# A Mamba block and an expert layer on Trainium2: 24 transposes of zeros ahead of the last sums of each iteration

## The chip, the cores and the metric

One core of a Trainium2 chip runs the whole program. The metric is the device time of one execution in microseconds; for the kernel before it is the median of three runs. Engines are named as the profile names them: PE is TensorE's matmuls, PEld its weight loads, DVE VectorE, ACT ScalarE, POOL GpSimd, and SP the engine that issues the DMAs.

## What is computed

The input x has 16 sequences of 256 tokens with 128 features. A small table made from a conditioning input gives every sequence a shift, a scale and a gate for each of the two halves of the block. The first half is a layer norm with shift and scale, a Mamba block in both directions, and a gated residual. The second half is a layer norm with shift and scale, a router that picks two of eight experts for each token, the experts (128 to 256 to 128 with GELU), and a gated residual. The part that matters here is the state-space scan of the Mamba block, for 256 channels d and 16 states n:

```python
def step(h, ins):
    d_t, B_t, C_t, u_t = ins
    dA = jnp.exp(d_t[:, :, None] * A)
    h = h * dA + (d_t * u_t)[:, :, None] * B_t[:, None, :]
    y_t = jnp.einsum('bdn,bn->bd', h, C_t)
    return (h, y_t)
...
y = y + u * Dp
y = y * jax.nn.silu(z)
```

So y is a sum over the 16 states n of h times C, plus u times Dp, and it is multiplied by silu(z) before the output projection.

## The kernel before

The 16 sequences are taken two at a time: eight chunks of 512 tokens. For each chunk there are 32 steps: 16 states n of the forward direction (F, steps 0 to 15) and 16 of the backward one (B, steps 16 to 31). An iteration i does the 32 steps of chunk i, and beside them, in small pieces, the second half of the block for chunk i - 1 (output projection, router, experts) and the preparation of what comes next (convolution, projections, softplus). Iterations 0, 1 and 7 are written out, iterations 2 to 6 are a loop. Behind the last iteration there is an ending that does the rest of the last chunk.

A step goes through four engines. ScalarE makes the decay exp(delta A) (`step`, lines 829 and 833). GpSimd makes the drive, delta u times B (`drive_step`, lines 1476 and 1481). VectorE scans along the 256 tokens (`scan`, line 1119), and for two steps at once it multiplies the states with C into `hc` (`times_c`, lines 1129 and 1134). TensorE adds the products of a step to y: `nsum` (line 461) transposes `hc` by an identity, 8 tiles of 128 x 128 for a step, into the open sums `yT` in PSUM, so a pair of steps is 16 transposes. `nsum_pair` (line 473) is the same for the last chunk's backward direction, where a step holds two states of one sequence. `skip_sum` (line 453) opens the sums of a direction with u times Dp. `yT` has four slices of 128 tokens by 256 channels, two to a PSUM bank: slices 0 and 1 are the first sequence, slices 2 and 3 the second.

The sums of the last pair of a direction come two steps late: those of the backward direction (steps 30 and 31 of iteration i - 1) run at step 0 of iteration i, and those of the forward direction at step 16. Right after them, at steps 1 and 17, VectorE's gate (`gate_y`, line 1142) multiplies `yT` by silu(z) in SBUF. It waits until all sums of the direction are there. Only then may TensorE open the next direction's sums.

The order of the work on each engine is written out by hand in tables: `PE_SIDE`, `ACT_SIDE`, `DVE_SIDE`, `POOL_SIDE` and `SP_SIDE` say which pieces an engine does behind which step (those with LAST in the name are for the last iteration), `BESIDE` says beside which step of VectorE a drive of GpSimd may start, and the two PSUM banks `bank0` and `bank1` pass from piece to piece in the order of the table. At step 0 the table of TensorE reads

```python
PE_SIDE = {0: "convB0/1 ybB0/0 convB1/0 ybB1/1", 1: "out/0 xdB/1 attT/0 dtB0/1 gr0/1 dtB1/0", ...
ACT_SIDE = {3: "yB0", 4: "gbnow uB0 uB1 yB1", ...
```

So behind the last sums TensorE does the backward convolution of the new chunk for the first half of the channels (`convB0`, line 410, eight matmuls), and then the transposes of the gated y (`ybB0`, line 533, which wait for the gate). ScalarE copies these to `y2` (`yB0`, line 841) at its step 3, before the decay of step 4 and before the pieces of its step 4; all that it does later stands behind this copy, and so does a part of GpSimd's work (the last product of chunk i - 2 waits for `gbnow`). TensorE's sums wait for VectorE with one line each, `pe.wait_ge(hc_done, t + 1)`, and count themselves in `summed`, for which the gate waits.

In the ending, behind the last iteration, TensorE does the sums of the very last pair (`nsum_pair` with m = 14 and 15), then `fill` by `fill` the experts of the last chunk (`t_hidden`, line 518, and `t_expert_out`, line 526), in an order written out by hand again. The last piece of the last iteration on TensorE is `th00`, a `t_hidden` of four matmuls.

`zeros` is a small tile in SBUF, [128, 4], set to 0 by GpSimd at the start; ScalarE copies it into the decay so that each sequence starts anew.

Of the kernel before, what the change touches and what calls it, by code (L numbers as in the profile page):

```python
# [9 lines left out]
P = 128  # L10
# [15 lines left out]
SB = 4  # L26
CRING = 4
CLAG = 3
HB = 4
GB = 4  # L30
GD = 3
# [110 lines left out]
def build(nc, x_l, modpack, wpack, bc_rows, out_l):  # L142
    ctx = ExitStack()
    with ctx:
        def sb(name, shape, dt=F32):
            return ctx.enter_context(nc.sbuf_tensor(name, shape, dt))
# [9 lines left out]
        def field(name):  # L156
            return wt[:, AT[name][0]:AT[name][1]]

        ident = field("ident")
# [22 lines left out]
        zeros = sb("zeros", [P, ND * CB])  # L182
# [31 lines left out]
        state = sb("state", [P, SB, WP])  # L214
        hc = sb("hc", [P, HB, ND, CT])

# [20 lines left out]
        yT = pb("yT", (P, TT, DI))  # L237
# [66 lines left out]
        def _(sp):  # L304
# [45 lines left out]
            def iteration(i, first=False, after=True, before=True, ends=True):  # L350
                for s in range(NSTEP):
                    load_b(NSTEP * i + s, 2 * i + s // NS, s // NS, s % NS, s if first else RING,
                           last=(not before and s == NSTEP - 1), half=(not before and s >= NS))
                    if not (first and s < CLAG):
                        load_c(NSTEP * i + s - CLAG, (s - CLAG) // NS % 2, (s - CLAG) % NS, s - CLAG if first else CRING,
                               half=(not before and s - CLAG >= NS))
                    for piece in SP_SIDE.get(s, "").split():
# [25 lines left out]
            iteration(NCH - 1, before=False)  # L383
            for s in range(NS - CLAG, NS):
                load_c(NSTEP * (NCH - 1) + NS + s, 1, s, CRING, half=True)
# [10 lines left out]
        def _(pe):  # L396
# [50 lines left out]
            def skip_sum(q, first=False):  # L447
                pe.wait_ge(uD_done, ND * (q + 1))
                if not first:
                    pe.wait_ge(gate_done, q)  # L450
                for k in range(ND):
                    for s in range(TT):
                        last = nc.tensor.matmul(yT[:, s, k * P:(k + 1) * P], uD[:, k, s * P:(s + 1) * P], ident,
                                                start=(k == 0 and s % 2 == 0), stop=False, is_transpose=True)
                last.then_inc(uD_read, 1)

            def nsum(t, q, n):
                pe.wait_ge(hc_done, t + 1)
                for k in range(ND):
                    for s in range(TT):  # L460
                        last = nc.tensor.matmul(yT[:, s, k * P:(k + 1) * P], hc[:, n % HB, k, s * P:(s + 1) * P], ident,  # L461
                                                start=False, stop=(n == NS - 1 and k == ND - 1 and s % 2 == 1),
                                                is_transpose=True)
                last.then_inc(summed, 1)

            def nsum_pair(t, m):
                pe.wait_ge(hc_done, t + 1)
                b = m // (NS // 2)
                part = hc[:, m % HB].rearrange("p k (j t) -> p (k j) t", j=2)
                for j in range(2):  # L470
# [159 lines left out]
            def iteration(i, before, skip, first=False, last=False):  # L630
                q0 = 2 * i
                for s in range(NSTEP):
                    t = NSTEP * i + s
                    if s % NS == 1:
                        skip_sum(q0 + s // NS, first=(first and s == 1))
                    if s % 2 == 0 and not (first and s == 0):
                        for n in (s - 2, s - 1):
                            if last and n >= NS:
                                nsum_pair(NSTEP * i + n, n - NS)
                            else:  # L640
                                nsum(NSTEP * i + n, q0 + n // NS, n % NS)
                    for piece in (PE_LAST if last else PE_SIDE).get(s, "").split():
                        use, of = piece.split("/")
                        if use not in skip:
                            side(use, of, i, skip, before)
# [18 lines left out]
            for j in range(2 * ND):  # L664
                last = nc.tensor.matmul(yT[:, j // 2, j % 2 * P:(j % 2 + 1) * P],
                                        field("dtb")[:, j:j + 1].to_broadcast([P, P]), ident, start=True, stop=True,
                                        is_transpose=True)
# [19 lines left out]
            def last_fills(i, skip):  # L687
                kept = {of: [x for x in uses if x not in skip] for of, uses in FILLS.items()}
                return {of: emptied(uses[-1], i) for of, uses in kept.items()}
# [5 lines left out]
            with pe.Fori(2, NCH - 1) as i:  # L695
                iteration(i, last_fills(i - 1, ONCE), ONCE)
            iteration(NCH - 1, last_fills(NCH - 2, ONCE), NEXT + ONCE, last=True)
            for m in (NS - 2, NS - 1):
                nsum_pair(NSTEP * LC + NS + m, m)
            held_by = {of: [x for x in uses if x not in NEXT + ONCE][-1] for of, uses in LAST_FILLS.items()}  # L700
# [390 lines left out]
        def _(dve):  # L1091
# [30 lines left out]
            def times_c(t, q, n, head):  # L1122
                dve.wait_ge(scan_done, t + 2)
                for m in (n, n + 1):
                    dve.wait_ge(c_loaded[m % CRING], 16 * (NS // CRING * q + m // CRING + 1))
                if head >= HB:
                    dve.wait_ge(summed, t + 2 - HB)
                if first_chunk(q - 2 * LC - 1):
                    nc.vector.tensor_tensor(hc[:, n % HB:n % HB + 2].rearrange("p m j (k t) -> p (m j) k t", k=ND),  # L1129
                                            state[:, n % SB:n % SB + 2, :].rearrange("p m (j k t) -> p (m j) k t", j=2, k=ND),  # L1130
# [455 lines left out]
```

## Time and profile before

| what | us |
|---|---|
| median of 3 runs | 1165.96 (1165.43 to 1167.72) |
| the profiled execution, its own time | 1170.01 |
| its span, first to last instruction | 1168.2 |
| VectorE busy in the span | 1024.8 (88%) |
| TensorE busy (matmuls) | 930.0 (80%) |
| ScalarE busy | 882.7 (76%) |
| GpSimd busy | 751.3 (64%) |
| mean granted TensorE clock | 0.915 of 2.4 GHz |

The profile is of one execution; its own time is 4.05 us above the median of the runs. Busy shares are means over the whole span. The granted clock of TensorE has two levels, 1.00 (2.4 GHz) and 0.50 (1.2 GHz); the windows give its mean over a stretch. In the timeline each row merges instructions that follow each other, with the start in us from the span's start, the time that they took together, the count (x16), and in brackets the idle time of the engine before them and what ended it. A matmul's end is modelled, and starts follow each other faster than a single matmul lasts.

### The profile page before, as it was taken

How to read it: one execution, taken by the hardware profiler on the slowest of the kernel's cores; microseconds unless marked ns; L12 is line 12 of the kernel's file. 1: busy time of each engine (PE TensorE's matmuls, PEld its weight loads, DVE VectorE, ACT ScalarE, POOL GpSimd, SP SyncE). 2: the span in 40 equal slices, each digit the busy share in tenths (PEclk: the TensorE clock that was granted, in tenths of full speed). 3: DMA queues.
4: the chain of work that ended last, by engine and by line, in shares of the span. 5: the costliest groups of instructions: out<-in, count | busy, mean ns of one | idle time of the engine just before them, and what ended most of it. 6: DMA issues, size and time to landing. Idle time of an engine off the chain costs nothing. (4 is left out here: it accounts for less than half of the span.)

```text
span 1168.2 us, 16884 instructions
## 1 busy us (share of the span) xinstructions
PE 930.0 (80%) x5128; PEld 684.4 (59%) x5128; DVE 1024.8 (88%) x953; ACT 882.7 (76%) x1351; POOL 751.3 (64%) x444
## 2 busy tenths in 40 slices
PE   6677758888878898779888888788987797776688
PEld 4356545756556575656656565565746566465477
DVE  1689999998999989998998989999899889789964
ACT  5675848978697986888688886879869687597753
POOL 1666687755687657876587556876677756766430
PEclk9768979899989999899998999899989899899899
DMA  4334443434444444334444444544454343343300
GB/s 175 118 118 144 134 151 127 130 120 127 134 142 135 124 125 148 120 122 148 123 132 127 126 119 139 134 130 126 126 145 120 123 136 121 113 130 116 119 28 10
DMA packets 82520, 145.58 MB, mean 125 GB/s; under 512 B 8880, under 2 KB 17328, under 8 KB 82352
## 3 DMA queue, kind: packets, MB, share of 16 engines
q1 hardware_dynamic: 82480, 145.08, 40.4%
q8 instruction: 21, 0.34, 0.1%
q14 instruction: 19, 0.16, 0.0%
HBM read 141.90 MB, written 3.15 MB: 124 GB/s over the span
## 5 line engine op out<-in xcount | busy, mean ns | idle before, releaser
L1481 POOL TENSOR_TENSOR drive<-du,b_sb 128x1024 f32<-128x1024 f32 x240 | 587.3, 2470 | 267.1 <-DVE hc L1134 214.4
L1119 DVE TENSOR_TENSOR_SCAN state<-decay,drive 128x1024 f32<-128x1024 f32 x256 | 578.5, 2276 | 37.0 <-ACT decay L833 20.8
L833 ACT ACTIVATE decay<-delta,amat 128x510 f32<-128x510 f32 x480 | 309.2, 680 | 71.7 <-DVE state L1119 70.9
L461 PE MATMUL yT<-wt,hc 128*128 128x128 f32 x1920 | 271.2, 304 | 97.3 <-DVE hc L1134 97.2
L1134 DVE TENSOR_TENSOR hc<-state,c_sb 128x2048 f32<-128x2048 f32 x120 | 323.2, 2694 | 10.8 <-PE yT L461 10.6
L461 PEld LDWEIGHTS yT<-wt,hc 128*128 128x128 f32 x1920 | 249.9, 158 | 123.9 <-DVE hc L1134 98.0
L559 PE MATMUL bank<-h2T,wt 128*128 128x512 f32 x222 | 134.6, 710 | 42.1 <-DVE acc L1174 21.9
L410 PE MATMUL bank<-hT,wconv 128*128 128x512 f32 x256 | 122.2, 626 | 9.5 <-ACT y L841 8.1
L565 PEld LDWEIGHTS bank<-wt,g 128*128 128x128 f32 x864 | 99.8, 192 | 16.4 <-ACT g L911 11.3
L565 PE MATMUL bank<-wt,g 128*128 128x128 f32 x864 | 103.9, 277 | 5.3 <-ACT g L911 3.7
L559 PEld LDWEIGHTS bank<-h2T,wt 128*128 128x128 f32 x222 | 41.1, 221 | 85.6 <-DVE acc L1174 29.3
L833 ACT ACT_TABLE_LOAD x69 | 88.5, 1283 | 1.2
L410 PEld LDWEIGHTS bank<-hT,wconv 128*128 128x128 f32 x256 | 49.5, 201 | 67.6 <-issue 54.8
L901 ACT COPY g<-bank 128x512 f32<-128x512 f32 x56 | 32.6, 583 | 71.9 <-PE bank L559 71.5
L1174 DVE SCALAR_TENSOR_TENSOR acc<-bank,wexp,acc 128x128 f32<-128x128 f32 x188 | 52.4, 341 | 23.4 <-PE bank L565 22.8
L1441 POOL TENSOR_TENSOR du<-delta,u 128x1024 f32<-128x1024 f32 x15 | 35.4, 2362 | 35.2 <-ACT delta L797 35.2
L1476 POOL TENSOR_TENSOR drive<-du,b_sb 128x1024 f32<-128x1024 f32 x16 | 39.2, 2473 | 22.6 <-DVE hc L1129 20.0
L418 PE MATMUL bank<-wt,hT 128*128 128x256 f32 x128 | 36.2, 418 | 16.3 <-ACT u L762 9.2
L418 PEld LDWEIGHTS bank<-wt,hT 128*128 128x128 f32 x128 | 24.5, 207 | 27.6 <-ACT u L762 15.1
L432 PE MATMUL bank<-dtwb,xdbl 9*128 9x256 f32 x128 | 35.6, 412 | 6.0 <-ACT xdbl L785 4.7
L841 ACT COPY y<-bank 128x512 f32<-128x512 f32 x30 | 17.4, 579 | 28.7 <-PE bank L533 28.7
L425 PE MATMUL bank<-u,wt 128*40 128x512 f32 x64 | 32.2, 628 | 7.2 <-ACT u L762 7.2
(224 smaller groups left out, 1152.9 us busy)
## 6 DMA issues: line engine op xcount, KB each, us to landing
b_sb<-bc_rows SPq DMA_DIRECT2D x256, 256.0 KB, 3.7
c_sb<-bc_rows SPq DMA_DIRECT2D x256, 256.0 KB, 3.6
wt<-wpack SPq DMA_DIRECT2D x1, 2304.0 KB, 11.6
x_in<-x_l SPq DMA_DIRECT2D x8, 256.0 KB, 3.8
x<-x_l SPq DMA_DIRECT2D x7, 256.0 KB, 2.9
out_l<-acc SPq DMA_DIRECT2D x7, 256.0 KB, 2.9
bc_rows<-xdbl SPq DMA_DIRECT2D x16, 64.0 KB, 1.6
wt<-wpack SPq DMA_DIRECT2D x1, 966.0 KB, 6.5
```

The lines of the kernel that those rows point to most:

```text
L410: last = nc.tensor.matmul(dst, wconv[:, d, j, k * P:(k + 1) * P], hT[:, :, at:at + SEQ], start=(j == 0), stop=(j == TAPS - 1))
L418: last = nc.tensor.matmul(dst[:, h * DI:(h + 1) * DI], hT[:, b, at:at + P], inw[:, d, DI:2 * DI], start=True, stop=True)
L432: last = nc.tensor.matmul(dst[:, h * DI:(h + 1) * DI], xdbl[32:33 + DTR, at:at + P], dtwb[32:33 + DTR, d, :], start=True, stop=True)
L461: last = nc.tensor.matmul(yT[:, s, k * P:(k + 1) * P], hc[:, n % HB, k, s * P:(s + 1) * P], ident, start=False, stop=(n == NS - 1 and k == ...
L559: nc.tensor.matmul(dst, w1[:, e, k * P:(k + 1) * P], h2T[:], start=True, stop=True).then_inc(h_full, 1)
L565: mm = nc.tensor.matmul(dst[:, s * DM:(s + 1) * DM], g[:, e % GB, k, s * P:(s + 1) * P], w2[:, e, k, :], start=(k == 0), stop=(k == KF - 1))
L833: nc.scalar.activation(seqs(decay, r)[:, k, :, here], delta[:, d, k, :].rearrange("p (b t) -> p b t", b=CB)[:, :, here], ACT.Exp, scale=am ...
L1119: nc.vector.tensor_tensor_scan(state[:, n % SB, :][:, rng], decay[:, n % DRING, :][:, rng], drive[:, r, :][:, rng], 0.0, ALU.mult, ALU.add ...
L1134: nc.vector.tensor_tensor(hc[:, n % HB:n % HB + 2], state[:, n % SB:n % SB + 2, :].rearrange("p j (k c) -> p j k c", k=ND), c_sb[:, n % CR ...
L1174: nc.vector.scalar_tensor_tensor(out=acc[:, s, :], in0=src[:, s * DM:(s + 1) * DM], scalar=wexp[:, s, e:e + 1], in1=acc[:, s, :], op0=ALU. ...
L1476: nc.gpsimd.tensor_tensor(pairs(drive, r), du[:, d, :, b * SEQ:(b + 1) * SEQ].unsqueeze(1) .to_broadcast([P, 2, ND, SEQ]), b_sb[:, r, :].r ...
L1481: nc.gpsimd.tensor_tensor(seqs(drive, r), du[:, d].rearrange("p k (b t) -> p k b t", b=CB), b_sb[:, r, :].rearrange("p (b t) -> p b t", b= ...
```

## The change

In front of the last sums of the backward direction (step 0 of the iterations 1 to 7, and once more behind the last iteration, ahead of the last `nsum_pair`s) TensorE runs 24 transposes of a tile of zeros (`zeros`, broadcast to 128 x 128) by the identity. They add to the open sums in slices 2 and 3 of `yT`, the first 128 channels, by turns, with neither `start` nor `stop`, so y stays as it is. They wait for no semaphore and set none. At step 16, ahead of the last sums of the forward direction, nothing is added.

```diff
--- before.py
+++ after.py
@@ -26,6 +26,7 @@
 SB = 4
 CRING = 4
 CLAG = 3
+IDLE_SUMS = 24
 HB = 4
 GB = 4
 GD = 3
@@ -453,6 +454,11 @@
                         last = nc.tensor.matmul(yT[:, s, k * P:(k + 1) * P], uD[:, k, s * P:(s + 1) * P], ident,
                                                 start=(k == 0 and s % 2 == 0), stop=False, is_transpose=True)
                 last.then_inc(uD_read, 1)
+
+            def keep_running():
+                for j in range(IDLE_SUMS):
+                    nc.tensor.matmul(yT[:, 2 + j % 2, 0:P], zeros[:, 0:1].to_broadcast([P, P]), ident, start=False,
+                                     stop=False, is_transpose=True)
 
             def nsum(t, q, n):
                 pe.wait_ge(hc_done, t + 1)
@@ -633,6 +639,8 @@
                     t = NSTEP * i + s
                     if s % NS == 1:
                         skip_sum(q0 + s // NS, first=(first and s == 1))
+                    if s == 0 and not first:
+                        keep_running()
                     if s % 2 == 0 and not (first and s == 0):
                         for n in (s - 2, s - 1):
                             if last and n >= NS:
@@ -695,6 +703,7 @@
             with pe.Fori(2, NCH - 1) as i:
                 iteration(i, last_fills(i - 1, ONCE), ONCE)
             iteration(NCH - 1, last_fills(NCH - 2, ONCE), NEXT + ONCE, last=True)
+            keep_running()
             for m in (NS - 2, NS - 1):
                 nsum_pair(NSTEP * LC + NS + m, m)
             held_by = {of: [x for x in uses if x not in NEXT + ONCE][-1] for of, uses in LAST_FILLS.items()}
```

## Rows read from the trace of the kernel before

**Rows 1.** The page: the span, and the busy time of each engine.

```profile
...
span 1168.2 us, 16884 instructions
...
PE 930.0 (80%) x5128; PEld 684.4 (59%) x5128; DVE 1024.8 (88%) x953; ACT 882.7 (76%) x1351; POOL 751.3 (64%) x444
...
```

**Rows 2.** The waits: engine, line, waited for: us in total, times, longest.

```profile
...
ACT y L841 <- PE bank L533: 28.7, 11, 4.9
...
DVE szT L1142 <- PE yT L461: 10.7, 10, 1.6
...
```

**Rows 3.** VectorE's timeline, step 0 of iteration 2: start, length (us), work, [idle before].

```profile
...
309.12 1.22 DVE L1142 TENSOR_TENSOR szT<-yT,szT 128x1024 f32<-128x1024 f32 x1 [1.26 <-PE yT L461]
...
312.45 2.27 DVE L1134 TENSOR_TENSOR hc<-state,c_sb 128x2048 f32<-128x2048 f32 x1
...
340.24 2.29 DVE L1119 TENSOR_TENSOR_SCAN state<-decay,drive 128x1024 f32<-128x1024 f32 x1 [0.59 <-ACT decay L833]
...
```

**Rows 4.** Timeline of TensorE at the same place.

```profile
...
297.92 3.66 PE L461 MATMUL yT<-wt,hc 128*128 128x128 f32 x32
305.71 3.27 PE L461 MATMUL yT<-wt,hc 128*128 128x128 f32 x16 [4.13 <-DVE hc L1134]
308.82 3.60 PE L410 MATMUL bank<-hT,wconv 128*128 128x512 f32 x8
...
```

**Rows 5.** Windows there: stretch, length, busy (count) of five engines, PEclk, DMA, GB/s.

```profile
...
297.92:301.42 3.50, 3.50 (x34) 3.42 (x32) 3.50 (x6) 2.22 (x5) 3.50 (x3) 1.00 0.58 138
301.42:305.03 3.61, 0.16 (x2) 0.00 (x0) 3.61 (x2) 1.30 (x2) 2.09 (x1) 1.00 0.44 138
305.03:308.44 3.41, 2.73 (x13) 2.73 (x14) 2.83 (x2) 0.55 (x1) 2.61 (x2) 0.50 0.30 97
308.44:312.27 3.83, 3.83 (x14) 1.85 (x12) 3.15 (x2) 0.75 (x2) 2.06 (x1) 1.00 0.67 228
...
```

**Rows 6.** Timeline of ScalarE at the same place.

```profile
...
312.98 0.58 ACT L841 COPY y<-bank 128x512 f32<-128x512 f32 x1 [3.79 <-PE bank L533]
...
```

**Rows 7.** Timeline of VectorE: the same gate in iterations 1 and 3 to 7.

```profile
...
173.93 1.23 DVE L1142 TENSOR_TENSOR szT<-yT,szT 128x1024 f32<-128x1024 f32 x1 [1.63 <-PE yT L461]
...
445.55 1.23 DVE L1142 TENSOR_TENSOR szT<-yT,szT 128x1024 f32<-128x1024 f32 x1 [1.35 <-PE yT L461]
...
580.42 1.23 DVE L1142 TENSOR_TENSOR szT<-yT,szT 128x1024 f32<-128x1024 f32 x1 [0.96 <-PE yT L461]
...
716.69 1.22 DVE L1142 TENSOR_TENSOR szT<-yT,szT 128x1024 f32<-128x1024 f32 x1 [0.83 <-PE yT L461]
...
853.17 1.22 DVE L1142 TENSOR_TENSOR szT<-yT,szT 128x1024 f32<-128x1024 f32 x1 [0.81 <-PE yT L461]
...
991.61 1.23 DVE L1142 TENSOR_TENSOR szT<-yT,szT 128x1024 f32<-128x1024 f32 x1 [1.25 <-PE yT L461]
...
```

**Rows 8.** Timeline of TensorE at step 0 of iteration 4.

```profile
...
577.32 2.98 PE L461 MATMUL yT<-wt,hc 128*128 128x128 f32 x16 [4.07 <-DVE hc L1134]
580.09 4.31 PE L410 MATMUL bank<-hT,wconv 128*128 128x512 f32 x8
...
```

**Rows 9.** Timeline of TensorE: sums behind 5.70 us and twice 2.89 us of idle.

```profile
...
170.25 3.65 PE L461 MATMUL yT<-wt,hc 128*128 128x128 f32 x16 [5.70 <-DVE hc L1134]
...
371.94 2.43 PE L461 MATMUL yT<-wt,hc 128*128 128x128 f32 x16 [2.89 <-DVE hc L1134]
...
508.37 1.97 PE L461 MATMUL yT<-wt,hc 128*128 128x128 f32 x16 [2.89 <-DVE hc L1134]
...
```

**Rows 10.** Timeline of TensorE at the end of the last iteration.

```profile
...
1126.92 1.13 PE L518 MATMUL bank<-hT,wt 128*128 128x256 f32 x4
1129.12 1.97 PE L473 MATMUL yT<-wt,hc 128*128 128x128 f32 x16 [1.07 <-DVE hc L1129]
...
```

**Rows 11.** Timeline of VectorE and of GpSimd in iteration 1.

```profile
...
156.35 4.46 DVE L1134 TENSOR_TENSOR hc<-state,c_sb 128x2048 f32<-128x2048 f32 x1
...
156.32 2.34 POOL L1481 TENSOR_TENSOR drive<-du,b_sb 128x1024 f32<-128x1024 f32 x1
...
```

## The prediction

> **What bounds the kernel now.** The page comes first: VectorE is busy for 88% of a span of 1168.2 us, TensorE's matmuls for 80% [rows 1]. VectorE sets the pace, so a gain must remove a stretch in which VectorE, or the engine that feeds its next scan, stands still. The list of waits names the one that this change touches: VectorE's gate (line 1142, which multiplies the sums in yT by silu(z)) waited for TensorE's last sums ten times, 10.7 us in all, and ScalarE waited 28.7 us for the transposes of line 533, which follow the same sums in TensorE's order [rows 2].
>
> The timeline of one such place, step 0 of iteration 2, shows why. VectorE has finished the scan that runs beside the sums, yet its gate starts at 309.12 only, after 1.26 us of waiting [rows 3]; it could have started at 307.86. TensorE had ended the sums of the pair before at 301.58, then idled 4.13 us until VectorE's products were ready, and needed 3.27 us for the 16 last sums, though the 32 before them took 3.66 us [rows 4]. The windows show the reason: in 301.42 to 305.03 TensorE did nothing and its clock was still at 2.4 GHz (1.00); from 305.03 to 308.44 it was at 1.2 GHz (0.50), and only after that at 2.4 GHz again [rows 5]. At the full clock 32 sums start within 3.50 us [rows 5], one each 0.109 us, and the tail of the last is 3.66 - 3.50 = 0.16 us; so 16 take 16 x 0.109 + 0.16 = 1.91 us. So 1.36 us of the 3.27 us is the fallen clock, which is the gate's wait and a little more.
>
> The second path out of this place is longer. After the sums TensorE does eight convolution matmuls (3.60 us) [rows 4] and four transposes of gated y, which ScalarE's copy at 312.98 has been waiting for for 3.79 us [rows 6]. ScalarE works in a fixed order; the decay that the scan at 340.24 waits for comes 27 us behind that copy, and that scan waits 0.59 us [rows 3]. So at that point ScalarE's path, not VectorE's, is the later by 0.59 us. Both start from the same 16 sums, and at that moment TensorE, ScalarE and VectorE's gate all hang on VectorE's last products: whatever is saved here shifts everything behind it.
>
> The same wait stands at the step 0 of all seven later iterations: 1.63, 1.26, 1.35, 0.96, 0.83, 0.81 and 1.25 us [rows 3, 7], 8.09 us together.
>
> **The change, term by term.**
>
> *The transposes themselves, seven places.* They wait for nothing, so they run right behind the sums before them. At the full clock 24 cost 24 x 0.109 = 2.6 us, and the idle time ahead of the last sums is 4.13 us [rows 4]; they end near 304.0 and the products come at 305.7. Cost: nothing, hidden by VectorE's own scan and products. If that cover were gone, at 1.2 GHz (2.73 us for 13 sums in the slow window [rows 5], 0.21 each), 24 would take 5.0 us and hold the sums up by 0.9 us. Nothing else is queued that they could delay: behind them in TensorE's order stand only these sums. They set no semaphore and move no DMA.
>
> *Whether the clock then stays up.* The trace holds no stream of zeros, so this is bounded by the nearest rows. The one end: zeros do nothing for the clock, gain 0. The other end: they act as the sums do. The sums are transposes too, and for them the rows are plain: from 297.92 to 301.42 TensorE did nearly nothing else and the clock stayed at 1.00; from 305.03 to 308.44 it did nothing else, from the lower level, and the clock rose behind it [rows 5]. I take this end, since in a transpose by the identity almost every product is zero whatever the data, and the columns streamed are the same. The idle time left is 4.13 - 2.6 = 1.5 us.
>
> Here a rule speaks against the change. The Trainium skill, "TensorE: Matmul & The Clock Gate", Part 4 (PE-mode transpose), says that for transposes the full rate "doesn't engage", because they do not count as a busy TensorE in the same way. By that rule the sum would be the first rival's. The trace does not bear it out for these float32 transposes, as the two windows just named show.
>
> *What each place gives.* Lower end: the gate's wait. Upper end: what the PE path loses to the clock. At place 2 that is 1.36 us. At place 4 the sums took 2.98 us and the convolution behind them 4.31 us instead of 3.60 us [rows 8]: 1.07 + 0.71 = 1.8 us, against a gate's wait of 0.96 us. ScalarE's path was the later one by 0.59 us, so there a place gives its gate's wait plus up to about 0.6 us. Places 2 and 3: 1.36 + 1.45 = 2.8. Places 4, 5 and 6, where the waits are short: 0.96 + 0.83 + 0.81 + 3 x 0.6 = 4.4. Place 7 runs the last iteration's other order, for which I take the wait alone: 1.25. Place 1 idles 5.70 us, not 4.13, so about 3 us stay empty even with 24 transposes. Two rows with 2.89 us of idle bound this: once the sums behind took 2.43 us, once 1.97 us [rows 9]. I take half of its wait, 0.8. Sum: 2.8 + 4.4 + 1.25 + 0.8 = 9.25, taken as 9.2 us; ends 0 and 11.7 (2.2 + 1.36 + 1.45 + 3 x 1.8 + 1.25, place 1 with its whole wait and 0.6).
>
> *The end.* There the transposes stand behind a matmul group that starts at 1126.92 and lasts 1.13 us. TensorE idles only 1.07 us before the very last sums, which start at 1129.12 and already run at the full rate (1.97 us) [rows 10]. The transposes fill 1127.9 to 1130.5, so the sums start 1.4 us later. Behind them wait the gate of the second half, and in TensorE's order all of the expert layer of the ending, with ScalarE's gelus behind that; the chain of work that ended last runs through these sums. Nothing hides it: +1.4 us, between 1.1 and 1.7.
>
> *What is late next.* Behind a gate that no longer waits, VectorE meets ScalarE's decays again (the 0.59 us stays where both paths gain alike). Where else the clock falls changes too, as every later place comes at another time; I take 0 for that, with 3 us either way, a little more than one place's largest gain.
>
> Sum: -9.2 + 1.4 = -7.8 us. It is made against the profiled execution, 1170.01 us with a span of 1168.2; that is 4.05 us above the median of 1165.96. Taken from the median: 1158.2 us.
>
> **The rivals.**
>
> 1. *Zeros do not hold the clock.* The change then does not do what its name says: the falls at 305.03 and its like stay, the transposes hide in the idle time, and the end costs 1.4 us: 1167.4. For it: no row has zeros as the data. Against: the two windows of rows 5. Chance 0.10.
>
> 2. *The gain is taken back later.* The clock stays up, but the rest of the iteration makes up for the early start, by waits that do not hang on this place. Then only a third of the 9.2 us is left: 3.1 - 1.4, so 1164.3. For it: VectorE waits at other places (0.59 us at 340.24). Against: that wait is on ScalarE's decay, which itself follows the late copy. Chance 0.10.
>
> 3. *Slower: a product of VectorE falls beside GpSimd's work.* A product with c took 2.27 us at 312.45, and 4.46 us at 156.35, where a drive of GpSimd (2.34 us) started with it [rows 3, 11]. The order of the two engines is written out by hand, and an earlier gate moves VectorE against GpSimd. If one product in each of seven iterations went from alone to beside, 7 x 2.19 = 15.3 us come on: -7.8 + 15.3 = +7.5, 1173.5. It decides from 1.1 us lost in an iteration, half such a step. Against: the first product behind the gate starts at 312.45 and would start near 311.2, and GpSimd's own work in this stretch hangs on the same ScalarE and VectorE steps. Chance 0.08.
>
> **How the numbers follow.** The forecast, clock held and most of the gain passed on, has 0.70; the rivals 0.10, 0.10 and 0.08; 0.02 is left for a slower case that I do not see. About 0.2%, 2.3 us, is what a measurement of this kernel can tell from no change. Faster: 0.70, and a little of rival 2: 0.71. Same: rival 1 and most of rival 2: 0.19. Slower: 0.10. The range: at the low end the upper prices, 11.7 - 1.4 = 10.3, with about the 3 us for other falls: 1153. At the high end it takes in rival 2 and stops just short of rival 1: 1166.5. Left out are rivals 1 and 3 and the tails, 2 in 10.
>
> **What would show it.** Right: the sums ahead of the gate of step 1 take 1.9 to 2.0 us at iterations 2 to 7, granted clock 1.00 from the zeros to the convolution; these gates wait for TensorE under 0.2 us; ScalarE's copy comes about 6 us behind the products, not 7.3; the last sums of all start about 1.4 us later after VectorE's products than before. Wrong: the sums still take 2.8 us or more with the clock at 0.50 (rival 1); the gates wait no more, yet a period between gates is as long as before (rival 2), with the product of line 1134 longer in the mean than 2694 ns (rival 3).

## The result, and the profile after

The changed kernel takes 1152.76 us (median of four runs, 1146.48 to 1157.94) against 1165.76 (four runs, 1165.43 to 1167.72): a ratio of 0.9881, 95% interval 0.9849 to 0.9914. It is faster by 13.0 us where 7.8 were forecast, and 0.24 us below the low end of the range. The profiled execution took 1157.18 us with a span of 1155.3; against the profiled one of before that is 12.9 us less of span, so the two traces can be set against each other term by term, with the care that single executions need.

The page of after, as [rows 1]:

```profile
span 1155.3 us, 17272 instructions
...
PE 940.6 (81%) x5320; PEld 696.9 (60%) x5320; DVE 1023.3 (89%) x953; ACT 884.2 (77%) x1351; POOL 750.3 (65%) x444
```

TensorE has 10.6 us more of work (192 more transposes), VectorE the same 953 instructions, and the span is shorter: the time came out of idle time. The waits of after, as [rows 2]:

```profile
ACT y L850 <- PE bank L539: 18.6, 10, 2.7
...
DVE szT L1151 <- PE yT L467: 3.3, 3, 1.6
```

The gate's wait fell from 10.7 to 3.3 us and from ten places to three; the seven at step 0 are gone, and the three that are left are gates of the forward direction. ScalarE's wait for the transposes of y fell by 10.1 us. TensorE at step 0 of iteration 2, as [rows 4]:

```profile
297.32 3.66 PE L467 MATMUL yT<-wt,hc 128*128 128x128 f32 x32
300.82 2.78 PE L460 MATMUL yT<-wt,zeros 128*128 128x128 f32 x24
305.24 1.97 PE L467 MATMUL yT<-wt,hc 128*128 128x128 f32 x16 [1.64 <-DVE hc L1143]
307.05 3.60 PE L411 MATMUL bank<-hT,wconv 128*128 128x512 f32 x8
```

The windows over the same stretch, as [rows 5]:

```profile
299.60:303.60 4.00, 4.00 (x37) 3.76 (x35) 4.00 (x5) 2.18 (x4) 3.44 (x2) 1.00 0.73 179
303.60:305.24 1.64, 0.00 (x0) 0.00 (x0) 1.64 (x2) 0.14 (x1) 0.00 (x0) 1.00 0.11 26
305.24:312.00 6.76, 6.01 (x29) 3.79 (x30) 6.76 (x4) 2.11 (x4) 4.66 (x2) 1.00 0.63 194
```

Where before stood 4.13 us of idle and then 3.41 us at 0.50, the zeros fill 2.78 us, 1.64 us stay idle, and the granted clock is 1.00 throughout. The 16 sums take 1.97 us instead of 3.27. VectorE and ScalarE at that place, as [rows 3, 6]; VectorE first:

```profile
307.33 1.23 DVE L1151 TENSOR_TENSOR szT<-yT,szT 128x1024 f32<-128x1024 f32 x1
```

```profile
311.20 0.59 ACT L850 COPY y<-bank 128x512 f32<-128x512 f32 x1 [2.47 <-PE bank L539]
```

The gate has no bracket: it starts when VectorE's own scan is done. ScalarE's copy starts 311.20 - 305.19 = 6.01 us after the products (they end 0.05 us ahead of the sums) where it was 7.32. TensorE's sums at the other six places, iterations 1 and 3 to 7:

```profile
172.05 1.97 PE L467 MATMUL yT<-wt,hc 128*128 128x128 f32 x16 [2.60 <-DVE hc L1143]
...
439.02 1.97 PE L467 MATMUL yT<-wt,hc 128*128 128x128 f32 x16 [1.47 <-DVE hc L1143]
...
574.13 1.97 PE L467 MATMUL yT<-wt,hc 128*128 128x128 f32 x16 [1.45 <-DVE hc L1143]
...
708.34 1.96 PE L467 MATMUL yT<-wt,hc 128*128 128x128 f32 x16 [1.50 <-DVE hc L1143]
...
843.38 1.97 PE L467 MATMUL yT<-wt,hc 128*128 128x128 f32 x16 [1.45 <-DVE hc L1143]
...
977.01 1.97 PE L467 MATMUL yT<-wt,hc 128*128 128x128 f32 x16 [1.56 <-DVE hc L1143]
```

Every place holds its clock, place 1 too, for which half a gain had been taken. And the end, as [rows 10]:

```profile
1112.66 1.13 PE L524 MATMUL bank<-hT,wt 128*128 128x256 f32 x4
1113.63 2.78 PE L460 MATMUL yT<-wt,zeros 128*128 128x128 f32 x24
1116.25 1.91 PE L479 MATMUL yT<-wt,hc 128*128 128x128 f32 x16
```

No bracket stands behind the last row: TensorE comes from the zeros straight to the sums, whose products were ready at 1114.80. Before, they started 0.05 us behind their products.

The sums of a place start when VectorE's products are done, so their starts cut the span into parts. One row of the windows for iterations 2 to 6 of before, and the same of after (stretch from the sums of place 2 to those of place 7):

```profile
305.71:988.21 682.50, 565.46 (x3140) 408.62 (x3141) 631.91 (x566) 548.18 (x826) 471.96 (x265) 0.93 0.43 130
```

```profile
305.24:977.01 671.77, 570.03 (x3260) 413.66 (x3260) 628.85 (x566) 549.28 (x826) 471.44 (x265) 0.95 0.44 132
```

| part | predicted | in the two traces |
|---|---|---|
| up to place 1 (170.25 to 172.05) | 0 | +1.8 |
| place 1 to place 2 (135.46 to 133.19) | -0.8 | -2.3 |
| places 2 to 6 (682.50 to 671.77) | -7.2 | -10.7 |
| place 7 to the very last sums (140.91 to 139.24), less the end | -1.25 | -3.1 |
| the end | +1.4 | +1.4 |
| sum | -7.8 | -12.9 |

The first line holds no edit: that stretch came out at 170.0 to 172.6 us in the other kernels too, and in three executions of one and the same kernel (below) 172.2, 170.3 and 170.3. The line of place 7 needs the same care. From VectorE's products at place 7 to its very last ones the trace of before has 140.9 us, but the five other kernels whose place 7 falls and carries no delay have 136.6 to 138.6, and the eight traces with it held and no delay have 134.1 to 137.8. So the trace of before is the longest of all there, most of the 3.1 us belongs to that one execution, and nothing shows 1.25 us to be wrong. Place 1 and the loop stand up to this: from place 1 to place 2 it is 134.9 to 137.4 us where the clock falls at place 1 and 132.4 to 133.2 where place 1 is held (leaving aside the two kernels below that hold step 16 too); the loop is set side by side in a table below. So the places 1 to 6 gave more than their price, and the question is why.

### The profile page after: what moved, and what is told of

The parts are those of the page before. It is cut to its first block and busy times, and to the rows that moved or that the text cites. A ratio compares the mean times of both kernels' runs of the same rounds, so it can differ in the third digit from the quotient of the medians.

```text
span 1155.3 us, 17272 instructions
## 1 busy us (share of the span) xinstructions
PE 940.6 (81%) x5320; PEld 696.9 (60%) x5320; DVE 1023.3 (89%) x953; ACT 884.2 (77%) x1351; POOL 750.3 (65%) x444
## 5 line engine op out<-in xcount | busy, mean ns | idle before, releaser
L467 PE MATMUL yT<-wt,hc 128*128 128x128 f32 x1920 | 262.4, 297 | 79.5 <-DVE hc L1143 79.4
L467 PEld LDWEIGHTS yT<-wt,hc 128*128 128x128 f32 x1920 | 242.1, 154 | 107.0 <-DVE hc L1143 86.8
L411 PE MATMUL bank<-hT,wconv 128*128 128x512 f32 x256 | 119.5, 615 | 9.9 <-ACT y L850 8.5
```

The costliest lines, as they stand in the source:

```text
L411: last = nc.tensor.matmul(dst, wconv[:, d, j, k * P:(k + 1) * P], hT[:, :, at:at + SEQ], start=(j == 0), stop=(j == TAPS - 1))
```

## The experiments

Each kernel is set against runs of the kernel before that were taken beside it; their medians were 1165.8 to 1166.9. The ratios are those on record with their 95% intervals, and are not quite the quotients of the medians. A fall is a stretch at the granted clock of 0.50. A loop iteration below is a fifth of the time from VectorE's last products at place 2 to those at place 7, in the profiled execution: 136.50 us before, 134.35 after. "Held" is a place at which the zeros kept the clock at 1.00.

**The end alone and the places alone.** The first kernel leaves out the zeros behind the last iteration, the second keeps only these.

```diff
             iteration(NCH - 1, last_fills(NCH - 2, ONCE), NEXT + ONCE, last=True)
-            keep_running()
```

```diff
-                    if s == 0 and not first:
-                        keep_running()
```

> The changed kernel without the 24 zeros behind the last iteration, so with those at the seven steps 0 alone. The end cost 1.34 us in the changed kernel's profile (from the first half's gate of the ending to the second half's gate 36.37 us, before 35.03). If the prediction's term for the end is right, that stretch is back at 35.0 us and the time is about 1.3 us under the changed kernel's, some 14 us under the kernel before. Rival, that the zeros at the end also hold the clock for the ending: the stretch behind the second gate (37.1 us) grows and the time is not under the changed kernel's.

> Only the 24 zeros behind the last iteration, none at the steps 0. Theory: the last sums start about 1.4 us later after VectorE's last products, nothing else changes: 1.3 us above the kernel before. Rival, that something else of the change (one more stretch of code on TensorE) moves the time: not within 0.5 us of that.

Without the end: 1151.56 us against 1166.31, ratio 0.9848 (0.9818 to 0.9877), 1.2 us below after. The end alone: 1167.13 against 1166.31, ratio 1.0007 (0.9994 to 1.002), +0.8 us, which an interval of 1.5 us either way can't tell from 1.3 nor from nothing. In the first one's trace TensorE's end is as in [rows 10] again:

```profile
1109.23 1.13 PE L524 MATMUL bank<-hT,wt 128*128 128x256 f32 x4
1111.43 1.97 PE L479 MATMUL yT<-wt,hc 128*128 128x128 f32 x16 [1.06 <-DVE hc L1137]
```

The times alone cannot tell what the end costs, but the traces can: from the first gate of the ending to its second it is 35.03 us before, 36.37 after, 35.04 without the end and 36.36 with the end alone, and behind the second gate 37.1 us are left in all four. So the zeros of the end do cost what was forecast and give nothing back, and the places alone gave 14.75 us by the medians (14.3 to 21.2 by the interval), not 9.2. All that follows starts from this kernel, "the places alone".

**Which of the two paths out of the place counts.** Two delays of about the size of the gain are put on one path each. In the one VectorE multiplies once more ahead of the gate of the backward direction, into a tile that nobody reads; in the other TensorE runs 11 transposes of zeros between the sums and the convolution, in the convolution's own bank, so only what comes behind them is late, not the gate.

```diff
                 dve.wait_ge(sz_done, CB * (q + 1))
+                if d == 1:
+                    nc.vector.tensor_tensor(twice[:], yT[:], szT[:, d], ALU.mult)
                 nc.vector.tensor_tensor(szT[:, d], yT[:], szT[:, d], ALU.mult).then_inc(gate_done, 1)
```

```diff
                 dst = bank[of]
+                if use == "convB0" and not first_chunk(i):
+                    for j in range(11):
+                        nc.tensor.matmul(dst[:, j % 4 * P:(j % 4 + 1) * P], zeros[:, 0:1].to_broadcast([P, P]), ident,
+                                         start=True, stop=True, is_transpose=True)
```

> The seven places with zeros, none at the end, and VectorE multiplies the backward direction's sums by silu(z) twice, first into a tile that nobody reads: the gate ends 1.2 us later, while TensorE's sums, convolution and transposes (which come 5.4 us behind the products, the gate's end then at 4.6) and ScalarE's copy stay. Theory A (TensorE's and ScalarE's path carries the gain): 0 to 3 us above e1_no_end. Theory B (the gate's wait carries it): 7 x 1.2 = 8.4 us above e1_no_end.

> The seven places with zeros, none at the end, and 11 more transposes of zeros (1.2 us at the full clock) behind the sums, in the bank of the convolution just ahead of it (iterations 1 to 7). The gate is not delayed, ScalarE's copy of y is, by 1.2 us. Theory A, that the gain is carried by TensorE's and ScalarE's path (sums, convolution, transposes, copy): 7 x 1.2 = 8.4 us above e1_no_end, and from products to the copy 7.2 us instead of 6.0. Theory B, that it is carried by the gate's wait: within 2 us of e1_no_end.

The late gate: 1163.17 us, 11.6 more than the places alone (ratio to before 0.9959, 0.9942 to 0.9976). The late convolution: 1158.52, 7.0 more (0.9923, 0.9908 to 0.9939). VectorE with the late gate at iteration 4, and TensorE with the late convolution there:

```profile
576.12 1.22 DVE L1152 TENSOR_TENSOR twice<-yT,szT 128x1024 f32<-128x1024 f32 x1
577.26 1.21 DVE L1153 TENSOR_TENSOR szT<-yT,szT 128x1024 f32<-128x1024 f32 x1
```

```profile
575.02 1.97 PE L467 MATMUL yT<-wt,hc 128*128 128x128 f32 x16 [1.47 <-DVE hc L1146]
576.82 1.36 PE L596 MATMUL bank<-wt,zeros 128*128 128x128 f32 x11
578.02 3.60 PE L411 MATMUL bank<-hT,wconv 128*128 128x512 f32 x8
```

Each delay is about 1.2 us long, seven times, 8.4 us in all, and the sums still run at the full clock. Neither is hidden. Whether the gate's costs more than its length is not shown: the places alone spread over 10.5 us, and in the profiles the loop iteration gets 1.1 us longer, not more than 1.2. So neither path decides by itself: both count, as the prediction had it. One reservation: the second multiplication is also 1.2 us more work for VectorE, the busiest engine, and not a pure delay of the gate.

**One place, the last place, the loop's places.** Three kernels hold the clock only at place 1, only at place 7, and only in the loop.

```diff
-                    if s == 0 and not first:
+                    if s == 0 and isinstance(i, int) and i == 1:
```

```diff
-                    if s == 0 and not first:
+                    if s == 0 and isinstance(i, int) and i == NCH - 1:
```

```diff
-                    if s == 0 and not first:
+                    if s == 0 and not isinstance(i, int):
```

> The 24 zeros at step 0 of iteration 1 alone (place 1), nowhere else. The prediction's price for this place was 0.8 us (half the gate's wait, the clock falling about every other time). Theory now, from the profiles: the clock stays up here, the copy of y comes 2.5 us earlier behind the products and the backward half of iteration 1 is 2 to 3 us shorter, so the time is 2 to 3 us under the kernel before. Rival: a gain at one place is taken back by falls at the next places (the places 2 to 7 keep theirs): under 1 us.

> The 24 zeros at step 0 of the last iteration alone (place 7). The prediction's price was 1.25 us, the gate's wait. Theory now: both paths are 1.2 to 1.4 us earlier and another fall of the clock behind it comes at a cheaper point, 2 to 3 us in all. Rival: 1.25 us and no more, and what the last iteration gained beyond that in the changed kernel came from the other places.

> The 24 zeros at step 0 of the iterations 2 to 6 alone (places 2 to 6). The prediction's price was 7.2 us. Theory now: 1.67 us a place, what the copy of y gains behind the products, 8.4 us. With the two kernels before, the three should add up to e1_no_end's gain of about 14.5 us, if the places are independent of each other; if the falls elsewhere depend on all of them, the sum is off by over 2 us.

Against 1166.63: place 1 alone 1166.60 (ratio 1.0005, 0.9984 to 1.0026), place 7 alone 1166.10 (0.9998, 0.9981 to 1.0015), the loop alone 1156.11 (0.9914, 0.9892 to 0.9937), so 10.5 us from five places priced at 7.2. In the profile of each, the held place does what it should: the copy comes 5.94 us behind the products at place 1 (8.48 before), 6.78 at place 7 (8.14), 6.01 in the loop. Yet the single places show nothing in the time, and the three add up to 11, not to 14.75. The intervals reach about 2 to 3 us either way. They all but exclude the 2 to 3 us that were expected of place 1 and of place 7, but not the prediction's 0.8 and 1.25, and whether the three add up is not settled. That a gain at one place is lost behind it is not shown either: in the profile of place 1 alone, place 1 to place 2 takes 133.1 us, 2.5 less than with place 7 alone, and the five loop iterations behind it are as long as there (681.2 and 681.1 us). What is clear is the loop: five held places gave 7.3 to 12.6 us by the interval, more than their price.

**Half as many zeros.** On the places alone:

```diff
-IDLE_SUMS = 24
+IDLE_SUMS = 12
```

> As e1_no_end with 12 zeros instead of 24 at each place: 2.8 us stay idle ahead of the sums, as at step 16, where the clock fell in about half of the iterations. Theory (what counts is whether the clock is held): the places are mixed, copies of y 6.0 us behind the products in some iterations and 7.3 to 7.7 in the others, and the time lies between the kernel before and e1_no_end, 1154 to 1162. Rival (any transposes ahead of the sums do it, by keeping TensorE's queue going): 12 are as good as 24, 1151.

The time was 1164.57 us against 1166.94 (ratio 0.9982, 0.9961 to 1.0003); the expectation missed. TensorE at place 2, and the sums of places 3 and 4:

```profile
302.55 1.47 PE L460 MATMUL yT<-wt,zeros 128*128 128x128 f32 x12
306.87 2.97 PE L467 MATMUL yT<-wt,hc 128*128 128x128 f32 x16 [2.84 <-DVE hc L1142]
...
443.27 2.84 PE L467 MATMUL yT<-wt,hc 128*128 128x128 f32 x16 [2.76 <-DVE hc L1142]
...
581.17 3.40 PE L467 MATMUL yT<-wt,hc 128*128 128x128 f32 x16 [2.77 <-DVE hc L1142]
```

With 2.8 us left idle (3.6 at place 1) the clock fell at all seven places (the copies came 7.4 to 8.8 us behind the products). Twelve zeros hold no place, and what they give, 2.4 us, can't be told from nothing by its interval.

**The same kernel again.** Two more executions of the places alone, unchanged, to see how much of a difference is the kernel's.

> e1_no_end once more, for a second profile: its runs spread over 10 us, those of the kernel before the change over 9 us around a narrow middle. Theory: the seven places are the same in each execution (6.0 us from products to copy, 6.8 in the last), and a longer or shorter execution differs in the halves with more or fewer falls elsewhere. Rival: the places themselves differ between executions.

> e1_no_end for a third profile, with the same expectations as e13_no_end_again.

The times were 1148.12 and 1151.16. The seven copies came 5.94, 6.01 five times and 6.78 us behind the products in each of the three executions, to the hundredth; the loop iteration was 134.06, 134.07 and 134.11 us in the mean. The held places are the same in every execution; one and the same iteration differs between the executions by up to 3.2 us (all lie between 131.4 and 136.2), and with them the total. The six timed runs of the places alone spread over 10.5 us (1143.91 to 1154.46). So the single iterations of one profile are not to be read; their mean over the loop is.

**Is the rest of the gain from falls behind the place?** A theory: with place 0 held, the clock falls less often at other steps. If that were the source, holding other steps would give as much. Two kernels add 12 transposes of zeros at steps 8 and 10 of the iterations 1 to 6, where idle time stands, one with step 0 held and one without; `keep_running` now takes the number of zeros.

```diff
+                    if s in (8, 10) and not first and not last:
+                        keep_running(12)
```

> As e1_no_end, and 12 zeros ahead of the sums of step 8 and of step 10 of the iterations 1 to 6, the stretch behind the place in which the profiles show most of the falls of the backward half. Theory (falls behind the place cost about 0.25 to 0.35 us for each us at the lower level): less low time behind the places, backward halves of the iterations 2 to 6 at 64 us or under (64.9 in e1_no_end's), and a time 1 to 4 us under e1_no_end. Rival (they cost nothing; the gain beyond the places has another source): within 1 us of e1_no_end, or above it.

> The kernel before with only the 12 zeros ahead of the sums of step 8 and of step 10 (iterations 1 to 6), none at the seven places. Theory (falls behind the place cost on their own): 1 to 5 us under the kernel before, while the clock still falls at the places and the copies come 7.3 to 7.7 us behind the products. Rival (with the place unheld, an iteration lasts 136.4 us whatever the rest does): within 1 us of the kernel before.

With step 0 held: 1150.88 us, 0.7 less than the places alone had, ratio 0.9863 (0.9829 to 0.9898). Without: 1167.13 against 1166.50, ratio 1.0002 (0.9978 to 1.0026). The sums of both steps ran at 1.00 in all six iterations of both profiles, where in the first profile of the places alone those of step 10 fell in four of six. The mean granted clock of the profiled execution rose from 0.920 (the places alone; 0.931 and 0.926 in their other two executions) to 0.939, and the time barely moved. With step 0 held the halves of the iterations from step 0 to step 16 took 64.2 to 64.7 us where 64 or under was expected, and the loop iteration 133.61 us against 134.06 to 134.11. So the theory found no support: at those two steps a held clock gives at most a small part of the gain. A gain of 1 to 2 us, with the place held above all, lies within the spread.

**The same delays on the kernel before.** This leaves another theory: as long as the clock falls at step 0, the length of an iteration is set by the fall, and what is saved or lost elsewhere disappears in it. Then the two delays of above must cost much less where the places are not held. Both edits, unchanged, on the kernel before (no zeros at step 0):

> The kernel before, with the edit of e4_gate_late alone: VectorE multiplies the backward sums by silu(z) twice, the gate ends 1.2 us later in seven iterations, ScalarE's copy (7.3 us behind the products) is not touched. On e1_no_end this cost 11.6 us. Theory S (with the place unheld, the falls fix the length of an iteration, 136.4 us, and take up what is added or saved): under 4 us above the kernel before. Theory T (each path costs what it is delayed, in either kernel): 8 to 12 us above it.

> The kernel before, with the edit of e3_conv_late alone: 11 transposes of zeros ahead of the backward convolution, none at the seven places; the clock is low there, so they take 1.2 to 2.3 us. On e1_no_end this cost 7.0 us. Theory S: under 4 us above the kernel before. Theory T: 7 to 15 us above it.

Against 1165.80: the late gate 1169.88 (ratio 1.0025, 1.0009 to 1.0042), +4.1 us where it cost 11.6 on the held kernel; the late convolution 1168.54 (1.0028, 1.0015 to 1.0041), +2.7 where it cost 7.0. For the late gate by itself there is a simpler reading: where the clock falls, ScalarE's copy comes later than on the held kernel, so the gate could be late without being the last (and the copy, expected at 7.3 us behind the products, came at 7.4 to 9.3 at the places 2 to 7). The late convolution has no such way out, as it delays the copy itself, to 8.6 to 8.8 us behind the products in the places 2 to 7 where before has 7.3 to 8.1. The delay is there, as TensorE's rows of the late convolution show, but the iteration does not get longer:

```profile
307.07 3.54 PE L461 MATMUL yT<-wt,hc 128*128 128x128 f32 x16 [4.15 <-DVE hc L1138]
...
443.69 3.50 PE L461 MATMUL yT<-wt,hc 128*128 128x128 f32 x16 [4.08 <-DVE hc L1138]
...
580.26 3.48 PE L461 MATMUL yT<-wt,hc 128*128 128x128 f32 x16 [4.08 <-DVE hc L1138]
583.58 1.36 PE L590 MATMUL bank<-wt,zeros 128*128 128x128 f32 x11
584.78 3.61 PE L410 MATMUL bank<-hT,wconv 128*128 128x512 f32 x8
...
716.82 3.47 PE L461 MATMUL yT<-wt,hc 128*128 128x128 f32 x16 [4.08 <-DVE hc L1138]
```

The sums of one iteration start 136.62, 136.57 and 136.56 us behind those of the last, although 1.2 us were added to each. The windows laid on the falls of that kernel (columns as in [rows 5], the clock is third from the end):

```profile
443.46:446.87 3.41, 3.18 (x15) 3.18 (x16) 2.38 (x2) 1.00 (x2) 3.06 (x2) 0.50 0.36 122
580.00:583.41 3.41, 3.15 (x15) 3.15 (x16) 2.40 (x2) 0.97 (x2) 3.04 (x2) 0.50 0.58 141
716.53:719.94 3.41, 3.12 (x15) 3.12 (x16) 2.44 (x2) 0.94 (x2) 3.00 (x2) 0.50 0.50 113
```

The falls stand 136.54 and 136.53 us apart, and the sums stand at the same spot in them, within 0.06 us. The kernel before shows the same spacing, though there the sums move against the falls. Its windows on the falls at places 4 to 6:

```profile
578.09:581.51 3.42, 3.42 (x13) 2.68 (x12) 2.46 (x2) 1.30 (x2) 3.42 (x2) 0.50 0.66 224
714.63:718.04 3.41, 3.41 (x12) 2.40 (x11) 2.58 (x3) 1.30 (x2) 3.41 (x2) 0.50 0.71 241
851.16:854.57 3.41, 3.41 (x13) 2.37 (x12) 2.60 (x3) 1.30 (x2) 3.41 (x2) 0.50 0.90 196
```

With those at 305.03, 441.56 and 987.69 they begin 136.53 us apart each time, to 0.01 us, while the sums start 0.68 us behind the beginning of the fall at place 2 and 0.94 us ahead of it at place 6 (850.22 against 851.16). So the spacing of the falls is not that of the sums. It is 136.53 us in seven of the eight kernels with step 0 not held in the loop, six of which are edited in different ways. In the eighth, with zeros at steps 8 and 10 only, it lies between 133.12 and 139.95 us, and the time is that of the kernel before all the same. The loop iteration of all kernels side by side, in us, shows the two groups:

| step 0 in the loop | kernel | loop iteration |
|---|---|---|
| not held | before | 136.50 |
| not held | end alone; place 1 alone; place 7 alone | 136.26; 136.24; 136.22 |
| not held | 12 zeros; steps 8 and 10 only | 136.53; 135.92 |
| not held | late gate; late convolution | 136.63; 136.58 |
| held | after; places alone (three executions) | 134.35; 134.06, 134.07, 134.11 |
| held | loop alone; with steps 8 and 10 | 133.50; 133.61 |
| held | late gate; late convolution | 135.15; 134.85 |

On the held kernel the late gate adds 1.1 us to an iteration and the late convolution 0.8; on the kernel before each adds 0.1.

**More of it.** The forward direction has the same place at step 16. First 16 zeros there, on top of the places alone; then also 12 at steps 8 and 10 and 20 ahead of the piece `hid4a`, in the iterations 1 to 6.

```diff
+                    if s == NS:
+                        keep_running(16)
```

```diff
+                    if s in (8, 10) and not first and not last:
+                        keep_running(12)
...
+                        if use == "hid4a" and not first and not last:
+                            keep_running(20)
```

> As e1_no_end, and 16 zeros also at step 16 of each iteration, ahead of the forward direction's last sums (idle 2.88 us there, the transposes fill 1.75). In the profiles the clock fell at this place in about half of the iterations, and then the copy of y came 0.7 to 2 us later than the 5.16 us without a fall. Theory (a held clock on this path is worth what the copy gains): copies at 5.2 us in every iteration, 3 to 7 us under e1_no_end. Rival (the gate has up to 0.8 us of slack here, VectorE's own work decides): within 2 us of e1_no_end.

> As e7_both, and zeros at three more stretches in which the profiles show the clock falling, in the iterations 1 to 6: 12 ahead of the sums of step 8 and of step 10, and 20 ahead of the experts' matmul that follows eo3 at step 23. Theory, that falls elsewhere cost time too (in e10_loop_only a backward half with 6.8 us at the lower level behind the place took 63.4 us, one with 13.7 us 65.9 us): some 2 to 8 us under e7_both, 1138 to 1144. Rival, that the falls elsewhere are hidden by VectorE's own work, or that the zeros hold up the sums there: within 1 us of e7_both, or above it.

Both directions: 1146.15 us against 1166.63, ratio 0.9843 (0.9824 to 0.9862), 5.4 below the places alone, within what was expected of the time. The copies of step 16 came at 5.16 us in the iterations 1 to 6, but at 7.64 in the last, where 3.01 us stayed idle and the clock fell. TensorE at step 16 of iteration 3, where 1.14 us stay idle:

```profile
498.00 1.91 PE L460 MATMUL yT<-wt,zeros 128*128 128x128 f32 x16
501.05 1.97 PE L467 MATMUL yT<-wt,hc 128*128 128x128 f32 x16 [1.14 <-DVE hc L1144]
```

With the further places: 1143.51 against 1166.94, ratio 0.9799 (0.9774 to 0.9824), runs from 1142.38 to 1145.42, the fastest of all; it is 2.6 us below both directions, where 2 to 8 were expected. In the profiles of both kernels 3.04 us stayed idle at place 1, and there the clock fell (the copy came 7.62 us behind the products). The loop iteration is 133.06 and 132.79 us, and now nearly the same one by one (133.0 to 133.1 with both directions, 132.6 to 133.3 with the further places). The mean granted clock is 0.933 and 0.949.

## Why the prediction missed the size

**What it had right.** The zeros run in the idle time and cost nothing there (2.78 us against the estimate of 2.6); they hold the granted clock at 1.00, the sums take 1.97 us, the seven gates do not wait, the copy comes 6.0 us behind the products, and the end costs 1.4 us in the trace. For what a page states: by the Trainium skill, "TensorE: Matmul & The Clock Gate", Part 4 (PE-mode transpose), the full rate "doesn't engage" for transposes. The three windows at 1.00 and the 1.97 us speak against that for these float32 transposes, of zeros as of data.

**The rivals.** The first (zeros do not hold the clock, 1167.4) falls by the windows. The second (the gain taken back later, 1164.3) falls by the loop, whose iterations got 2.15 us shorter, more than the gates had waited. The third (products beside GpSimd, 1173.5) falls by the mean of the product, which was 2694 ns before; the group in the profile of after, with busy time, mean ns, and idle before:

```profile
L1143 DVE TENSOR_TENSOR hc<-state,c_sb 128x2048 f32<-128x2048 f32 x120 | 323.0, 2692 | 11.1 <-PE yT L467 11.0
```

**The step that failed** is the price of a place, together with "Where else the clock falls changes too, as every later place comes at another time; I take 0 for that". The price was read off the place's own waits: (1.36 + 1.45 + 0.96 + 0.83 + 0.81 + 3 x 0.6) / 5 = 1.44 us for one in the loop. Its own path did gain about that: the copy came 1.31 to 1.68 us sooner behind the products (7.32 to 7.69 before, 6.01 after). But a loop iteration got shorter by 2.15 us in the changed kernel, by 2.4 us in the mean of the three executions without the end, and by 3.0 us with the loop's places alone. So 0.7 us and more an iteration came on top, 3.5 us over the loop of the changed kernel. Place 1 was priced at half its wait, because 3 us would stay idle; 2.60 us did, and its clock held all the same: 2.3 us instead of 0.8. These two terms, 3.5 and 1.5 us, make up nearly all of the 5.2 us between forecast and measurement. Place 7 is not part of it, and that the two traces differ by nearly the same as the medians is in part luck: the 1.8 us that after lost ahead of place 1 and the long last stretch of before's trace cancel.

**What the runs showed in its place.** While the clock falls at step 0, an iteration lasts 135.9 to 136.6 us in the mean of all eight such kernels: two delays that cost 11.6 and 7.0 us on the held kernel cost 4.1 and 2.7 on the kernel before, and held clocks at steps 8 and 10 do not show in the time either. The falls stand 136.53 us apart in seven of the eight, with the late convolution as without. Once the place is held, an iteration is 2.15 to 3.0 us shorter and a delay of 1.2 us lengthens it by 0.8 to 1.1. A price read at the place sees only the first part, the wait; that the iteration also has one length with all these edits no row of a single place tells.

**What stays open.** That the fall keeps the iteration at its length is argued from these pairs, not shown step by step: nothing but the zeros at step 0 differs between the late convolution that costs 7.0 us and the one that costs 2.7. By which chain it does so, why the falls come at that spacing, and how the 2.15 us divide between the place and what it frees, was not settled. Nor was the spread: the kernel before has most runs within 2 us of 1166, the places alone spread over 10.5, and with the late convolution (2.8 us) and with the further places (3.0) it is narrow again.

## What to carry to other kernels

Where TensorE idles ahead of a short burst that other engines wait for, look at the granted clock under the burst; harmless work in that idle time can hold it, and how much of it is needed has to be tried (here 24 transposes held it with 1.5 us left idle, and with 2.6 at place 1, but not with 3.04 there; 12, with 2.8 us left, held it nowhere), and it must stand only where idle time covers it (+1.4 us at the end, where 1.07 us did not). A wait that returns at the same spot of every iteration may be more than its own length: try a delay of known size next to it. If the iteration does not get longer, a price read from the wait alone may be too low, as it was here. Falls that keep one spacing while the work moves against them, as in the trace of before, may be a sign of this, and one that stands in the first profile already. Hold all places of a loop in one experiment: a gain of one or two us at a single place was too small to be told here.

## What was not expected of the hardware

Transposes of zeros held the granted clock as transposes of data did: 1.00 over 299.60 to 312.00 with 24 of them in it. Twelve zeros did not do so at any of seven places, with 2.8 us of idle left (3.6 at place 1). The falls came 136.53 us apart in seven kernels, also where the sums came up to 1.6 us earlier in them from one place to a later one. The length of an iteration was the same within 0.15 us with and without 1.2 us of extra work as long as the clock fell at its step 0. And a higher mean clock by itself was worth little: with steps 8 and 10 held as well it was 0.939 instead of 0.920, and the time was 0.7 us less, within the spread.
